# Moving the adds and one-hots of a graph kernel's message loop to earlier tiles, and draining GpSimd at the end of its first block

### What does this kernel compute?

```python
edge_index = jnp.stack([src, dst])
x = _layernorm(x + _L0_gnn_ref(x, src, dst, edge_weight, L0_gnn_kernel, L0_gnn_bias), axis=-1)
...
m_in = jnp.concatenate([h[src], h[dst], edge_attr], axis=1)
m = relu(m_in @ eW1 + eb1) @ eW2 + eb2
agg = jax.ops.segment_sum(m, dst, num_segments=h.shape[0])
h_upd = relu(jnp.concatenate([h, agg], axis=1) @ nW1 + nb1) @ nW2 + nb2
return _layer_norm(h + h_upd, ln_gamma, ln_beta)
...
x = _layernorm(x + _L1_gnn_ref(x, edge_index, edge_attr_64, ...), axis=-1)
```

### What does the change do?

The adds of an octet move from five to eight steps behind its last tile to three to six steps behind it. The one-hots are built eight tiles ahead instead of four, with the same ring of 16 tiles. The first block now ends with a drain of GpSimd, which it left out before. The step loops of ScalarE and TensorE end two steps earlier; the steps cut off hold no work.

```diff
         evac_at.setdefault(last + 2, []).append(o)
         turn_at.setdefault(last + 3, []).append(o)
         for j in range(4):
-            add_at.setdefault(last + 5 + j, []).append(4 * o + j)
+            add_at.setdefault(last + 3 + j, []).append(4 * o + j)
...
-                with nc.Block(no_gpsimd_drain=True) as block:
+                with nc.Block() as block:
...
                         hots(0)
+                        hots(4)
                         for s in range(n_tiles):
                             join(s)
-                            if s % 4 == 0 and s + 4 < n_tiles:
-                                hots(s + 4)
+                            if s % 4 == 0 and s + 8 < n_tiles:
+                                hots(s + 8)
                             for k in add_at.get(s, []):
                                 if k % 2 == 0:
                                     columns(k)
...
-                        for s in range(n_tiles + 10):
+                        for s in range(n_tiles + 8):
...
-                        for s in range(n_tiles + 10):
+                        for s in range(n_tiles + 8):
```

### Where does the old version spend its time?

How to read it: one execution, slowest core, us unless ns; L and a number is a source line. 1 busy time by engine, 2 the same in 40 slices (tenths; PEclk the granted TensorE clock), 3 DMA queues, 4 the chain that set the end, 5 groups by cost and what they waited for, 6 DMA issues and landing times. The chain is left out here.

```text
span 1315.4 us, 21417 instructions
## 1 busy us (share of the span) xinstructions
PE 1114.4 (85%) x4757; PEld 535.7 (41%) x4757; DVE 782.4 (59%) x2205; ACT 669.9 (51%) x1668; POOL 767.0 (58%) x649
## 2 busy tenths in 40 slices
PE   5567867766889827998999999999998998799996
PEld 4434433332566603433333333333332333355554
DVE  8389989989533258304666656666664656034454
ACT  2356445444233215536878778788776887000010
POOL 0178888888888811233777777777775662222222
PEclk9778789889999959998999999999998999799998
DMA  9687778777887778585898899999998884000000
GB/s 335 252 140 124 134 123 130 112 112 121 126 120 116 88 230 290 179 314 159 277 275 278 280 284 285 284 291 279 299 293 244 252 258 128 27 24 33 18 17 34
DMA packets 134056, 242.15 MB, mean 184 GB/s; under 512 B 23492, under 2 KB 72005, under 8 KB 133148
## 3 DMA queue, kind: packets, MB, share of 16 engines
q0 software_dynamic: 62512, 136.01, 44.4%
q1 hardware_dynamic: 70444, 94.28, 24.0%
q10 hardware_dynamic: 960, 10.35, 2.0%
HBM read 184.00 MB, written 56.56 MB: 183 GB/s over the span
## 5 line engine op out<-in xcount | busy, mean ns | idle before, releaser
L1423 PE MATMUL ps_p_ma<-rhs_ma,lhs_ma 97*128 97x512 f32 x784 | 383.7, 620 | 22.8 <-DMA lhs_ma<-in_eaT 12.8
L1202 POOL DMA_INDIRECT gatA<-A_scratch,sci x324 | 309.2, 954 | 153.9 <-issue 84.1
L830 POOL DMA_INDIRECT table_scratch<-msg_q,idx_q x204 | 331.5, 1625 | 83.3 <-issue 57.4
L1275 DVE TENSOR_TENSOR gatA<-ps_p_ma,gatA 128x512 f32<-128x512 f32 x324 | 217.8, 683 | 82.9 <-PE ps_p_ma L1423 58.4
L1423 PEld LDWEIGHTS ps_p_ma<-rhs_ma,lhs_ma 97*128 97x128 f32 x784 | 138.5, 193 | 227.5 <-issue 174.4
L750 PE MATMUL ps_k_d<-kr_d,lw_d 128*128 128x250 f32 (+3 forms) x376 | 147.6, 509 | 66.3 <-DVE M L608 33.1
L1360 ACT ACTIVATE gatA<-gatA 128x512 f32<-128x512 f32 x324 | 198.8, 614 | 7.2 <-DVE gatA L1275 6.6
L1293 DVE TENSOR_TENSOR M<-ps_s_ma,M 128x128 f32 x264 | 75.2, 285 | 136.7 <-PE ps_s_ma L1440 131.4
L1350 ACT ACTIVATE lhs_ma<-drow_ma,nwin 32x128 f32<-32x128 int32 (+1 forms) x264 | 116.4, 441 | 29.1 <-DMA drow_ma<-in_dst_row 28.8
L750 PEld LDWEIGHTS ps_k_d<-kr_d,lw_d 128*128 128x128 f32 x376 | 70.3, 218 | 118.2 <-ACT lw_d L672 58.1
L686 ACT COPY msg_q<-ps_m_q 128x1024 f32<-128x1024 f32 x51 | 51.6, 1012 | 119.6 <-DMA table_scratch<-msg_q,idx_q 64.9
(11 more groups left out here) (154 smaller groups left out, 1454.7 us busy)
## 6 DMA issues: line engine op xcount, KB each, us to landing
rhs_ma<-B_scratch SPq DMA_DIRECT2D x264, 64.0 KB
srow_q<-in_src_row SPq DMA_DIRECT2D x51, 256.0 KB, 4.0
lhs_ma<-in_eaT SPq DMA_DIRECT2D x98, 128.0 KB
table_scratch<-M ACTq DMA_DIRECT2D x3, 3328.0 KB, 16.0
win_q<-xk_scratch SPq DMA_DIRECT2D x204, 32.0 KB
A_scratch<-wts SPq DMA_DIRECT2D x25, 256.0 KB, 2.0
B_scratch<-wts SPq DMA_DIRECT2D x25, 256.0 KB, 3.4
drow_ma<-in_dst_row SPq DMA_DIRECT2D x98, 64.0 KB
```

Source lines behind the costliest of these rows:

```text
L830: pool.indirect_dma_start(table[table_of[i]][:, :], bass.IndirectOffsetOnAxis(ap=idx[:, i % (4 * IQ):i % (4 * IQ) + 1], axis=0), msg[:, s, ...
L1202: pool.indirect_dma_start(gat(t), None, A_d[:, :], bass.IndirectOffsetOnAxis(ap=sci[:, t:t + 1], axis=0)).then_inc(m_gat[t % NGAT], 16)
L1275: dve.tensor_tensor(gat(t), ps_p[:, t % PB, :], gat(t), ALU.add).then_inc(m_join, 1)
L1423: pe.matmul(ps_p[:, t % PB, :], lhs[0:SW + EA + 1, t % (4 * NQ), :], rhs[0:SW + EA + 1, b % 8, :], start=True, stop=True).then_inc(m_prod, 1)
```

### How long did it take before?

| | before |
|---|---|
| time, median of 3 runs | 1319.6 us (1317.25 to 1321.41) |
| profiled execution | 1317.25 us, span 1315.4 us |
| TensorE (PE) busy | 1114.4 us, 85% |
| VectorE (DVE) busy | 782.4 us, 59% |
| ScalarE (ACT) busy | 669.9 us, 51% |
| GpSimd (POOL) busy | 767.0 us, 58% |
| join (L1275), mean of one | 683 ns, x324 into gatA |
| relu (L1360), mean of one | 614 ns, x324 on gatA |
| copy of the sums (L1366), mean of one | 581 ns, x66 |
| gather (L1202), mean of one | 954 ns, x324 into gatA |
| mean granted TensorE clock | 0.932 of full |

### What was predicted before the run?

TensorE was taken to bound the message loop. 1319.6 + 18 (phase one) + 3 (phase two) + 1 (drain) - 0.6 (tail) = 1341 us, shaded to 1338; 8 times in 10 within 1318 to 1356.

### Faster or slower?

Change in run time: +3.3%.

The changed kernel took 1362.1 us (median of five runs, 1361.55 to 1365.5) against 1319.4 us before (also five runs): 1.033 times as long, 95% interval 1.0314 to 1.0344, or 42.7 us more. The profiled execution has a span of 1361.5 us against 1315.4 us.

What follows compares the result with a forecast made beforehand.

Steps and rivals of the forecast that it cites:

- TensorE sets the pace, and VectorE's idle time is a lead that it needs: Message loop: TensorE always busy, VectorE idles 3.5 us of a 9.7 us octet; moving its waits earlier spends that lead.
- The stall of an octet in the first phase: Phase one, 32 octets: late transposes and a late product stall TensorE 0.3 to 0.9 us an octet, about 18 us.
- another 3 were taken off the sum: Whole kernel: the summed forecast of 1341 us was shaded to 1338, as TensorE's ends are modelled.
- The product that waits behind the early adds: Phase one: join 8m+3 ends near 771.8 us, after the transposes; product 8m+9, reusing its bank, is wanted near 771.5.
- The transposes' delay: Phase one: transposes that started at 769.27 us start near 769.9, behind a later join, relu and copy of the sums.
- The second phase: 34 octets of four tiles: adds level with the transposes, join plus relu just fits; 0 to 0.2 us each, about 3 us.
- The drain, put at 1 us for want of a row: End of first block: GpSimd's drain falls in a gap where VectorE already idles 8.83 us; put at 1 us.
- The other side: Message loop: stalls vanish, earlier adds free sum banks, some of 17 us TensorE idle goes; about 1311 us; faster by over 0.3%: 0.10.

### Why the direction was right and the size was not

The prediction was 1338 us, within 1318 to 1356; the kernel went from 1319.4 to 1362.1 us. The main cause of the 42.7 us is that two waits of VectorE were moved in front of joins that TensorE needs at once, and TensorE sets the pace. The early adds have the larger part. With the adds alone put back the changed kernel took 1334.3 us, 27.8 us less; with the one-hots alone put back 1346.6 us, 15.5 us less; with the drain alone taken away 1357.9 us, 4.2 us less. Each of these three comes from four runs and is uncertain by about 9 us either way, so the last is not clear of noise. The length of an octet, which repeats to 0.01 us in undisturbed stretches, is the firmer evidence: 0.64 us more by the adds, 0.52 us more by the one-hots, and both together 1.16 us. Laid on the kernel before with the drain (1323.2 us), the adds cost 23 us and the one-hots 11 us.

Below, 8m is the first tile behind an octet of eight tiles. TensorE's product of tile t writes into the bank of tile t-6, so it waits for that tile's join.

**TensorE sets the pace, and VectorE's idle time is a lead that it needs.** Right. No work was added to the loop, VectorE was 59% busy, and the loop still grew by 35 us, because VectorE now waits at a tile whose successors TensorE wants soon. In the changed kernel the one-hots waited 3.23 us for the sums before join 8m+1, and the first add 1.46 us for the transposes before join 8m+3; with the one-hots put back that add waited 4.26 us.

**The stall of an octet in the first phase: 0.3 to 0.9 us, taken as 0.55, thus 18 us.** This is the term that failed: the mechanism was right, its size was not. The octet went from 9.69 to 10.85 us, 1.16 us more, and the first phase (first add of the first octet to that of the last) from 304.4 to 338.6 us, 34 us more. So 16 of the 24 us between forecast and result stand in this term; another 3 were taken off the sum because TensorE's ends are modelled. Three things were mis-sized.

- The product that waits behind the early adds (tile 8m+9) was said to be wanted near 771.5, 1.6 us after the transposes, and to be let go at 771.8: 0.3 us. That fits a product of about 1 us. The timeline of the kernel before has five products between 769.71 and the sums at 774.10, 0.88 us each, and 0.86 us from one product to the next; a row for one product shows 1.02 us, so its end lies behind the next one's start. With that spacing the product is wanted 1.30 us after the transposes begin. With the one-hots put back it started 1.76 us after (768.43 to 770.19): 0.46 us. The Trainium skill says in "Perfetto Trace Analysis", under "Tensor Engine Instruction (MATMUL, LD_WEIGHTS)", that the profiler estimates the end of a TensorE instruction from its size and does not observe it. By that rule distances are to be read from start to start, and this case's trace agrees (0.86 to 0.88 against 1.02 us).
- The transposes' delay was put at 0.6 us and measured 0.46 us (2.28 us from product to transposes instead of 1.82). These two, 0.6 and 0.3 us, make the 0.9 us at the top of the range, and 0.55 was taken. Nothing in the rows supported that discount: they fall one behind the other on the engine that sets the pace, and they add. With only the early adds an octet lost 0.64 us, with only the early one-hots 0.52 us, with both 1.16 us.
- The 0.18 us that is left of the adds' 0.64 comes behind the first wait, as the timeline with the one-hots put back shows. The second matmul of the product that waited starts 0.53 us after its first instead of 0.43. And VectorE has no lead there when it goes through join, one-hots, add: its steps of 0.8 to 1.0 us (joins at 768.93, 769.73, 770.72 in the changed kernel) are as long as TensorE's product, so product 8m+11 gets the join it needs only at the last moment and takes 0.08 us more in the same way.

**The second phase: 0 to 0.2 us for each of 34 octets, about 3 us.** The sum is near what the profiles show, 192.2 us before and 194.6 after, but by luck: the step was wrong. The undisturbed octet rose from 5.1 to 5.7 us, three times the upper bound. The prediction checked that join plus relu fit behind two products before the sums, and they do; missed was the second of these products, whose own bank waits for the join behind the first add. The timeline of the changed kernel:

```profile
1104.34 0.60 PE L1441 MATMUL ps_s_ma<-ident,sst_ma 128*128 128x128 f32 x4
1104.78 1.02 PE L1424 MATMUL ps_p_ma<-rhs_ma,lhs_ma 97*128 97x512 f32 x2
1106.19 1.10 PE L1424 MATMUL ps_p_ma<-rhs_ma,lhs_ma 97*128 97x512 f32 x2 [0.39 <-DVE wab L1275]
```

Over 33 octets 0.6 us would be 20 us. Little of it showed because the phase was already slower than its floor: 33 times 5.1 us is 168 us, and it took 192 us before, with waits for transfers. Waits of TensorE in this phase (total, times, longest), before (929 to 1121 us) and then changed (973 to 1168 us):

```profile
PE ps_p_ma L1423 <- DMA lhs_ma<-in_eaT: 12.6, 13, 1.7
```

```profile
PE ps_p_ma L1424 <- DVE gatA L1275: 7.1, 19, 0.4
PE ps_p_ma L1424 <- DMA lhs_ma<-in_eaT: 3.2, 4, 2.2
```

The waits for transfers fell from 12.6 to 3.2 us, so with a slower octet the transfers are mostly there in time; that this is why so little showed is argued and not tested. The phase varied from 190.4 to 195.2 us among three kernels with the same octet floor of 5.1 us and unchanged one-hots, so the 2.4 us more after the change are within that spread.

**The drain, put at 1 us for want of a row.** Probably too low. It lengthened the gap between the last scatter and VectorE's next work from 5.2 to 11.7 us or more in every profile that had it. The kernel before with the drain alone took 3.0 us more, but the interval (0.1 to 6.6 us) reaches below 1 us.

**The other side: stalls vanish in TensorE's queued work, and early adds free the sum banks.** It did not happen. From 610 to 850 us the profile before has no wait of TensorE's matmuls at all, so there was nothing for the early adds to free. In the second phase TensorE's matmuls waited for transfers and for ScalarE, not for a bank. The profile does put 17.1 us of idle time of the weight loads for the sums (960 to 1100 us) down to VectorE's adds, but after the change the same idle time stands there without them (16.7 us). With the adds one step earlier instead of two nothing was gained either (1321.4 against 1320.2 us, ratio 0.9973 to 1.004).

**It is a threshold, not a slope.** With the adds four steps behind the octet, and nothing else changed, the loop ran at the old 9.69 us; at three steps, at 10.33 us with the one-hots where they were. TensorE has six product banks and so wants join 8m+3 1.30 us after the transposes begin, and join 8m+4 0.86 us later. The join behind the first add lets its product go 1.76 us after. That is late for one, by 0.46 us, and in time for the other, which is wanted at 2.16 us. The Trainium skill gives the accumulator eight banks ("PSUM — Partial Sum Buffer", "PSUM: the matmul accumulator"); the kernel's six for products and two for sums fill them, so a seventh product bank is not to be had. No run here tried a split of the eight banks other than six and two.

### What carries over to other kernels?

When a change moves a wait of an engine that is not the bottleneck, ask which of the bottleneck's next instructions depends on what comes behind that wait, and compare two distances from the same event: when that instruction would start by itself, read from start to start, and when its input can be there. A difference below zero is paid once per round and adds to others of its kind; above zero it is free, so one step in the schedule can be the whole effect. Before work is moved ahead of time in a ring, look at which round's release its place waits for: here eight more places (24 instead of 16) removed the whole cost of the earlier one-hots.

### What did the runs show of the hardware?

The drain of GpSimd at the end of a block, where the kernel had already waited for all of GpSimd's scatters, took about 6.6 us of the time between two stages (5.2 us in the three profiles without it, 11.7 to 11.9 us in the five with it). Added alone to the kernel before, it cost 3.0 us in the timed median, with an interval of 0.1 to 6.6 us; how much of it is made up later in the kernel stays open.
